# Softmax attention layers: three PSUM banks for the row maxima, one for the projections, and later turns of the values

## The diff under test

The blocks of the maxima rotate through three banks (3, 4, 7) where they had two. The turned maxima ("mr0" to "mr3") no longer take a turn in that rotation: they go to the late ring, bank 1, between the turned values. All projections, the gate or the rebuilds of the experts share bank 0 one after the other; bank 7's ring is gone. In layer 2 the eight rebuilds, which were done in pairs over two banks, are done one by one in bank 0. A ring is now counted in the order of the plan (`ring.order`) in place of the order of a list of names.

The copy of the turned maxima and the copy of the attended values move from VectorE to ScalarE. The maxima of a group are planned one step sooner (LAST_MAX 8 for 7), the copy of the attended values 1.6 steps later and their turn and division 2.5 steps later. The steps of norm, projections, gate and output get new times.

```diff
-LAST_MAX = 7
+LAST_MAX = 8
...
-            L.mturns = len(L.maxes) + 1
+            L.mturns = len(L.maxes)
...
         def pe_max_rows(pe, L, b, g):
-            n, view = max_rows_view(L, b, g)
-            pe.wait_ge(L.mx_free.sem, L.mx_free.at(START, n + 1 - len(L.MX)))
+            view = max_rows_view(take(pe, L, b, f"mr{g}"))
...
-        def dve_max_rows(dve, L, b, g):
-            n, view = max_rows_view(L, b, g)
-            dve.wait_ge(L.mx_full.sem, L.mx_full.at(START, n + 1))
-            dve.wait_ge(L.nmrow.sem, L.nmrow.at(b, 16 * max(g - 1, 0)))
-            dve.tensor_copy(L.nmT[:, g % 2, :], view).then_inc(L.mx_free.sem, 1)
+        def act_max_rows(act, L, b, g):
+            view = max_rows_view(there(act, L, b, f"mr{g}"))
+            act.wait_ge(L.nmrow.sem, L.nmrow.at(b, 16 * max(g - 1, 0)))
+            emptied(L, f"mr{g}", act.copy(L.nmT[:, g % 2, :], view))
...
-        def dve_attended(dve, L, b, g):
-            dve.wait_ge(L.p_free.sem, L.p_free.at(b, (g + 1) * L.slots))
-            dve.tensor_copy(L.oT[:], bank[2][:]).then_inc(L.po_free.sem, 1)
+        def act_attended(act, L, b, g):
+            act.wait_ge(L.p_free.sem, L.p_free.at(b, (g + 1) * L.slots))
+            act.copy(L.oT[:], bank[2][:]).then_inc(L.po_free.sem, 1)
...
                     steps += [(begin - LAST_MAX + 2.0, "max_rows", g, 0, b),
+                              (begin - LAST_MAX + 2.6, "copy_rows", g, 0, b),
                               (begin - LAST_MAX + 2.9, "send_rows", g, 0, b),
-                              (end + 0.6, "attended", g, 0, b), (end + 2.1, "turn", g, 0, b),
-                              (end + 2.9, "divide", g, 0, b)]
+                              (end + 2.2, "attended", g, 0, b), (end + 4.6, "turn", g, 0, b),
+                              (end + 5.4, "divide", g, 0, b)]
...
         def layer0():
-            L = attention_plan(0, True, ["xnT", "q", "logit"], [f"pt{g}" for g in range(NG)] + ["aT", "out"],
-                               [bank[3], bank[4]], [bank[5], bank[6]], 10, float(HD) ** -0.5, copies=NHALF,
-                               second=["k", "v", "rank"])
+            L = attention_plan(0, True, ["xnT", "k", "q", "v", "logit", "rank"], [f"pt{g}" for g in range(NG)] + ["aT", "out"],
+                               [bank[3], bank[4], bank[7]], [bank[5], bank[6]], 10, float(HD) ** -0.5, copies=NHALF)
...
-                    (-46.0, "center", 0), (-43.5, "scale", 0), (-42.2, "norm", 0), (-41.5, "copy_norm", 0),
-                    (-40.2, "k", 0), (-39.3, "split_k", 0), (-38.3, "split_k_rest", 0),
-                    (-39.2, "q", 0), (-38.4, "split_q", 0), (-37.0, "v", 0), (-36.2, "add_v", 0),
+                    (-48.0, "center", 0), (-44.0, "scale", 0), (-42.0, "norm", 0), (-41.3, "copy_norm", 0),
+                    (-40.0, "k", 0), (-39.2, "split_k", 0), (-37.6, "split_k_rest", 0),
+                    (-38.0, "q", 0), (-37.3, "split_q", 0), (-36.0, "v", 0), (-35.2, "add_v", 0),
...
-                        (-30.0 + 3 * i, "rebuild", i), (-29.2 + 3 * i, "differ", i), (-28.3 + 3 * i, "square", i))] + [
+                        (-30.0 + 1.6 * e, "rebuild", e), (-29.4 + 1.6 * e, "differ", e), (-28.5 + 1.6 * e, "square", e))] + [
```

More of the change, by code:

```diff
@@ L107, in __init__, with count @@
         self.bank, self.names, self.full, self.done = bank, names, full, done
+        self.order = None
     def number(self, name):
         return self.names.index(name)
+    def count(self, signal, b, name, plus):
+        if self.order is None:
+            return signal.at(b, self.number(name) + plus)
+        return signal.at(Batch(0, 0), self.order[b.index, name] + plus)
 def causal_score_blocks():
@@ L228, in signal, with attention_plan @@
             return made_now
-        def attention_plan(n, causal, early, late, mx_banks, st_banks, p_ring, scale, biased=False, copies=1,
-                           second=()):
+        def attention_plan(n, causal, early, late, mx_banks, st_banks, p_ring, scale, biased=False, copies=1):
             L = Layer()
@@ L270, in attention_plan @@
             L.kd = nc.dram_tensor(f"k_parts{n}", [NPART, HD, H, T], BF16, kind="Internal").ap()
-            common_signals(L, n, early, late, second)
+            common_signals(L, n, early, late + [f"mr{g}" for g in range(NG)])
             s = lambda name, k, before=0: signal(name, n, k, before)
@@ L290, in attention_plan, with common_signals @@
             return L
-        def common_signals(L, n, early, late, second=()):
+        def common_signals(L, n, early, late):
             s = lambda name, k, before=0: signal(name, n, k, before)
@@ L302, in common_signals @@
             rings = [L.early, L.late]
-            if second:
-                rings.append(Turns(bank[7], second, s("second_full", len(second), 1), s("second_done", len(second), 1)))
             L.rings = rings
@@ L323, in there @@
             t = turns(L, name)
-            eng.wait_ge(t.full.sem, t.full.at(b, t.number(name) + 1))
+            eng.wait_ge(t.full.sem, t.count(t.full, b, name, 1))
             return t.bank
@@ L368, in dve_scale @@
             dve.wait_ge(L.stat.sem, L.stat.at(b, 2 * NT))
-            dve.wait_ge(L.early.full.sem, L.early.full.at(b, 0))
+            if b.index >= 2:
+                there(dve, L, whole(b.index - 2), "xnT")
             if L.sorted is not None:
@@ L485, in store_max_rows @@
         def store_max_rows(eng, L, b, g):
-            eng.wait_ge(L.mx_free.sem, L.mx_free.at(START, L.max_turn[b.index, g, "rows"] + 1))
+            ready(eng, L, b, f"mr{g}")
             eng.dma_start(copy_of(L.Qx, b)[KMAX:P, g * HG:(g + 1) * HG, :],
@@ L682, in act_step @@
                 act_exp(act, L, b, g, i)
+            elif what == "copy_rows":
+                act_max_rows(act, L, b, g)
+            elif what == "attended":
+                act_attended(act, L, b, g)
             elif what == "send_rows":
@@ L696, in dve_step @@
                 dve_max(dve, L, b, g, i)
[L697 to L700, removed]
             elif what == "divide":
@@ L765, in lay_out, with filled @@
                     steps += [(begin - LAST_MAX + 2.0, "max_rows", g, 0, b),
+                              (begin - LAST_MAX + 2.6, "copy_rows", g, 0, b),
                               (begin - LAST_MAX + 2.9, "send_rows", g, 0, b),
-                              (end + 0.6, "attended", g, 0, b), (end + 2.1, "turn", g, 0, b),
-                              (end + 2.9, "divide", g, 0, b)]
+                              (end + 2.2, "attended", g, 0, b), (end + 4.6, "turn", g, 0, b),
+                              (end + 5.4, "divide", g, 0, b)]
                 steps += [(n * NG * S + at, what, 0, i, b) for at, what, i in own(n)]
             L.steps_in_time = sorted(steps, key=lambda step: step[0])
-            turns_taken = [(b.index, g, "rows" if what == "max_rows" else i)
-                           for _, what, g, i, b in L.steps_in_time if what in ("max", "max_rows")]
-            L.max_turn = {key: n for n, key in enumerate(turns_taken)}
+            maxes = [(b.index, g, i) for _, what, g, i, b in L.steps_in_time if what == "max"]
+            L.max_turn = {key: n for n, key in enumerate(maxes)}
+            taken = [(b.index, filled(what, g, i)) for _, what, g, i, b in L.steps_in_time]
+            for ring in L.rings:
+                ring.order = {key: n for n, key in enumerate(key for key in taken if key[1] in ring.names)}
+                assert len(ring.order) == NBATCH * len(ring.names)
+        def filled(what, g, i):
+            if what in ("turn", "max_rows", "hidden", "rebuild"):
+                return {"turn": f"pt{g}", "max_rows": f"mr{g}", "hidden": f"h{i}", "rebuild": f"r{i}"}[what]
+            return {"norm": "xnT", "turn_att": "aT", "choice": "merit"}.get(what, what)
         def load(sp, L, dst, src):
@@ L777, in load @@
             L.loads += 1
[L779 to L823, removed]
         def routed_plan(L, n, experts, top, ups):
@@ L1879, in layer2 @@
         def layer2():
-            L = attention_plan(2, True, ["xnT", "q", "h0"] + [f"r{e}" for e in range(0, E2, 2)] + ["loss"],
+            L = attention_plan(2, True, ["xnT", "k", "q", "v", "h0", "h1"] + [f"r{e}" for e in range(E2)] + ["loss"],
                                ["pt0", "pt1", "pt2", "a", "pt3", "aT", "out"],
-                               [bank[3], bank[4]], [bank[5], bank[6]], 10, float(HD) ** -0.5,
-                               copies=NHALF, second=["k", "v", "h1"] + [f"r{e}" for e in range(1, E2, 2)])
+                               [bank[3], bank[4], bank[7]], [bank[5], bank[6]], 10, float(HD) ** -0.5, copies=NHALF)
             s = lambda name, k, before=0: Signal(sem(f"{name}2"), k, before)
@@ L1941, in pick @@
                 def pick(b):
-                    sp.wait_ge(L.late.full.sem, L.late.full.at(b, 0))
-                    settle(sp)
+                    if b.index:
+                        there(sp, L, whole(b.index - 1), "out")
```

(40 more changed lines are left out.)

66 lines of the change are left out of this document (32 added, 34 removed).

## The program it belongs to

```python
xn = _layernorm(x, axis=-1)
x = x + _L0_attn_ref(xn, ...) + _L0_ffn_ref(xn, ...)     # causal softmax; 16 experts, best 4 of each row
xn = _layernorm(x, axis=-1)
x = x + _L1_attn_ref(xn, ...) + _L1_ffn_ref(xn, ...)     # linear attention; best 1 of 8 experts
xn = _layernorm(x, axis=-1)
x = x + _L2_attn_ref(xn, ...) + _L2_ffn_ref(xn, ...)     # causal softmax; 8 rebuilds, least loss of each batch
xn = _layernorm(x, axis=-1)
x = x + _L3_attn_ref(xn, ...) + _L3_ffn_ref(xn, ...)     # full softmax with bias; best 2 of 8 experts
# each softmax attention:
w = softmax(mask(q @ k.T * scale)); a = w @ v
```

## The kernel as it stood

| what | value |
|---|---|
| time, median of 3 runs | 3093.67 us (3091.43 to 3107.04) |
| the profiled execution: its time, its span | 3095.74 us, 3093.9 us |
| mean granted TensorE clock | 0.919 of full |
| busy: TensorE, weight loads, VectorE, ScalarE, GpSimd | 82%, 51%, 53%, 40%, 19% |
| attention of layer 0, layer 2, layer 3 (roughly, by the busy times of 50 us stretches) | 0 to 640 us, 1720 to 2340 us, 2350 to 3090 us |

### Profiler output for the unedited kernel

How to read it: one execution, slowest core, us unless ns; L and a number is a source line. 1 busy time by engine, 2 the same in 40 slices (tenths; PEclk the granted TensorE clock), 3 DMA queues, 4 the chain that set the end, 5 groups by cost and what they waited for, 6 DMA issues and landing times. The chain is left out here.

```text
span 3093.9 us, 46048 instructions
## 1 busy us (share of the span) xinstructions
PE 2525.4 (82%) x16331; PEld 1590.1 (51%) x16466; DVE 1633.7 (53%) x4008; ACT 1235.5 (40%) x2270; POOL 585.9 (19%) x594
## 2 busy tenths in 40 slices
PE   3677777778988489999889478887885999999997
PEld 2344444458878256666678134444443555555553
DVE  6566666620000255555423576666665666666663
ACT  0233333434444323324022144444451555555555
POOL 3423222200000645544000411111100000000000
PEclk6799889989999689999989599989997999999999
DMA  3211222046666201000055211111202111111011
GB/s 107 69 56 56 66 64 65 29 136 198 192 199 188 68 20 26 25 22 14 8 171 169 57 46 47 53 50 55 55 18 79 42 47 47 47 42 36 29 41 29
DMA packets 117396, 214.10 MB, mean 69 GB/s; under 512 B 21000, under 2 KB 90161, under 8 KB 110257
## 3 DMA queue, kind: packets, MB, share of 16 engines
q1 hardware_dynamic: 104048, 186.88, 20.2%
q0 software_dynamic: 10240, 20.99, 2.4%
q10 hardware_dynamic: 2880, 3.28, 0.4%
HBM read 158.50 MB, written 51.40 MB: 68 GB/s over the span
## 5 line engine op out<-in xcount | busy, mean ns | idle before, releaser
L530 DVE TENSOR_REDUCE arena<-bank 128x1 f32<-128x512 f32 (+3 forms) x1216 | 781.8, 658 | 549.8 <-PE bank L520 306.2
L599 ACT ACTIVATE arena<-bank 128x512 f32<-128x512 f32 x640 | 372.6, 597 | 632.0 <-PE bank L589 541.2
L506 PE MATMUL bank<-arena 125*128 125x512 bf16 (+3 forms) x1536 | 472.8, 346 | 156.2 <-DVE arena L530 101.6
L599 ACT ACTIVATE arena<-bank,arena 128x512 f32<-128x512 f32 x512 | 339.8, 687 | 326.5 <-PE bank L584 119.9
L577 PE MATMUL bank<-arena 128*128 128x512 bf16 (+3 forms) x1401 | 402.6, 334 | 43.2 <-ACT arena L599 25.2
L614 PE MATMUL bank<-arena 128*32 128x512 f32 (+3 forms) x3072 | 337.8, 529 | 0.8 <-ACT arena L599 0.8
L577 PEld LDWEIGHTS bank<-arena 128*128 128x128 bf16 x1536 | 138.5, 100 | 343.7 <-ACT arena L599 165.0
L506 PEld LDWEIGHTS bank<-arena 125*128 125x128 bf16 x1536 | 142.8, 102 | 301.8 <-DVE arena L530 171.0
L963 POOL DMA_INDIRECT back_rows<-sorted_out,back_now x160 | 154.6, 966 | 560.8 <-issue 260.1
L1198 ACT ACTIVATE arena<-bank,arena 128x256 f32<-128x256 f32 x320 | 132.1, 471 | 194.0 <-PE bank L1248 193.9
L1344 DVE TENSOR_TENSOR arena<-bank,arena 128x256 f32<-128x256 f32 x80 | 34.0, 424 | 325.2 <-PE bank L1043 325.2
(11 more groups left out here) (250 smaller groups left out, 3649.1 us busy)
## 6 DMA issues: line engine op xcount, KB each, us to landing
arena<-in_L_ffn_w SPq DMA_DIRECT2D x80, 578.0 KB, 4.0
arena<-k_parts SPq DMA_DIRECT2D x48, 576.0 KB
arena<-q_parts SPq DMA_DIRECT2D x48, 576.0 KB
arena<-in_L_ffn_w SPq DMA_DIRECT2D x24, 768.0 KB, 4.6
arena<-sorted_in SPq DMA_DIRECT2D x104, 128.0 KB, 2.4
sorted_out<-arena SPq DMA_DIRECT2D x104, 128.0 KB, 4.0
k_parts<-arena SPq DMA_DIRECT2D x24, 384.0 KB
q_parts<-arena SPq DMA_DIRECT2D x72, 128.0 KB
```

The lines of the kernel that those rows point to most:

```text
L506: ins = pe.matmul(mx[:, k * w:(k + 1) * w], Qx[0:KMAX, h, q * P:(q + 1) * P], Kx[0:KMAX, h, 0:w], start=(k == 0 or not L.causal), stop=not ...
L530: dve.reduce_max(L.mx[:, g % 2, q, heads[0]:heads[-1] + 1], mx[:, 0:w * len(heads)].rearrange("p (j k) -> p j k", k=w), AX.X).then_inc(L.m ...
L599: act.activation(L.probs[:, n % L.PR, 0:w], st[:, 0:w], ACT.Exp, scale=L.scale).then_inc(L.st_free.sem, 1)
```

## Timing with the edit

The kernel now needs 2.1% less time.

The changed kernel takes 3034.4 us (median; 3030.8 to 3040.9) where the kernel before took 3100.6 us on the same chips: a ratio of 0.979, 95% interval 0.9773 to 0.9807, or 66 us. The profiled execution has a span of 3038.7 us for 3093.9 us.

What follows compares the result with a forecast made beforehand. The prediction took TensorE to set the pace, with idle time in layers 0 and 2 to win. It summed 68 + 20 - 24 = 64 us off 3093.7, about 3030 us, range 2975 to 3082.

Steps and rivals of the forecast that it cites:

- the largest term of the sum: Maxima, all layers: two thirds of TensorE's 101.6 us wait for reductions to free a bank would go, 68 us.
- TensorE sets the pace and its idle time is what can be won: Softmax layers: TensorE works 38.7, 40.7 and 44.5 of 50 us in layers 0, 2, 3; idle in 0 and 2 is winnable.
- A third bank, with the turned maxima out of its rotation: Maxima: TensorE runs one block further ahead while a norm or split holds VectorE; 68 of 101.6 us go.
- The later turn and ScalarE's copy take away 20 of 26 us: Turn of the attended values, layer 0: 20 of the 26.1 us TensorE waits for VectorE's copy would go.
- VectorE's copies add nothing of their own: Every group: VectorE loses copies of 684 and 405 ns, already counted in the reductions' delay, so no separate gain.
- k, q and v through one bank cost 24 us: Projections: q waits for both passes over k; 1 us of new waits for each of 24 batches, 24 us.
- The strongest way to a slower kernel: Projections and rebuilds in one bank: TensorE queues at hand-overs, 5 us a batch, 120 us lost, about 3125 us; slower 0.07.

## Looking back

### Why the prediction was right

The time forecast was 3030 us, 64 less than before, and the change took 3034, 66 less. That it came so near is luck: the largest term of the sum was put down to the wrong part, and its errors cancelled.

**The main cause of the 66 us is that TensorE waits less for VectorE, and it is the moves of work and of steps that do this, not the bank swap.** With two banks for the maxima, two for the projections and the old early times, the four late moves alone (turned maxima out of the rotation, copies on ScalarE, maxima one step sooner, values turned later) took 0.969 of the time before, 95 us less. TensorE's wait for the reductions of the maxima was 33.4 us there for 101.6, and its idle time ahead of the turn of the values 3.9 for 35.1. With the new times of norm, projections, gate and rebuilds (the early times) as well it was still 0.970. Swapping a projection bank for a third bank of maxima then raised it to 0.979, 28 us of the gain given up: 46 us lost by the one projection bank, some 17 won back by the third bank.

**TensorE sets the pace and its idle time is what can be won: right.** It worked 2522 us after and 2525 before, and its idle time fell from 568 to 517 us. Layers 0 and 2 gave 65 of the 78 us won inside the layers, layer 3 gave 13, as the forecast had it. The granted clock rose from 0.919 to 0.928 in the mean, and 4 us less busy time is all that TensorE shows of it.

**"A third bank, with the turned maxima out of its rotation, takes away two thirds of the 101.6 us in which TensorE waits for the reductions, 68 us": the step that failed.** The wait fell further than that, to 6.0 us. But without the third bank, all else changed, it was 39 us, and the time 3052 us for 3034, with intervals that overlap. So the last 33 us of that wait bought some 17 us. In all, the third bank took 52 us of idle time away ahead of the maxima, and 46 came up elsewhere: ahead of the scores it rose from 50 to 84 us, nearly all of it in layer 0, ahead of the turn of the maxima from 56 to 69. (That this turn had 25 us in the kernel before is another matter: the later copy of the values alone brought it to 67.) The turn needs VectorE to have finished the group, and no number of banks makes it finish sooner; that last sentence is read from the code and the waits, not tried alone. The prediction took the name of a wait (a bank not yet free) for its cause (an engine behind with its queue).

**"The later turn and ScalarE's copy take away 20 of 26 us": the wait went, and the later turn alone cost time.** With the late times alone the turn's wait in the whole kernel fell from 29.6 to 1.8 us and the kernel took 32 us more, and TensorE's wait for the reductions rose from 101.6 to 123.3 us. In the plan VectorE's copy then stood just ahead of the last reduction, which is the likely reason. The maxima one step sooner put the reduction ahead of the copy again: they had no term in the prediction and were worth 47 us on top of that (78.4 us of that wait). Whether they gain anything without the later turn was not tried.

**"VectorE's copies add nothing of their own": wrong.** Moving the 96 pairs to ScalarE was worth 54 us with two banks and 19 us in the changed kernel. They were counted as part of the reductions' delay. But with three banks the wait for the reductions is 6 us with either engine's copies, and with two banks it differs by 11 us (44.0 to 33.4). A larger part is read at the turn of the values: there TensorE waited 22.2 us (8.5 with three banks) for VectorE's copy of the turned maxima, which holds the late bank, and not at all for ScalarE's.

**"k, q and v through one bank cost 24 us": right in kind, too small.** The second projection bank, put back with two banks for the maxima, took 46 us off. The wait of k and q for VectorE's passes is 23.4 us, as forecast. The sum left out the rebuilds, which wait 13.9 us where the second bank leaves them no wait, and the start of layer 2, where nothing else fills the gaps: there the changed kernel needs 44.7 us from the first turned rows to the first maxima, and 33.3 with two banks for the maxima and two for the projections. The granted clock is 0.50 there, 1.2 GHz, and two of the rebuilds' matmuls take 2.07 us, where two 512-column f32 matmuls of layer 2 take 1.02 us at 1.00 in the kernel before. With the second bank the same eight rebuilds run without a wait, the clock rises to 1.00 among them, and they take 9.1 us for 22.5. The Trainium skill, page "TensorE: Matmul & The Clock Gate", Part 1, states that 1.2 GHz is the default and that activity releases it; the trace agrees, as TensorE had stood idle for 25.7 us before this stretch, and with the second bank the clock rose after TensorE had begun to work without a gap.

**The strongest way to a slower kernel, 120 us lost by the projections' bank, did not come.** Its mechanism was real, at 46 us for 24 batches, and the gain it was set against was larger than thought.

**How the errors cancelled.** In the one order tried, the third bank and the way out of the rotation gave 44 us where 68 were forecast, and the later turn with ScalarE's copies gave 22 where 20 were (32 lost, 54 won). The maxima one step sooner gave 47 where nothing was forecast, and the one projection bank took 46 where 24 were. So 24 us too many on the banks for the maxima and 22 too few on the projections' bank stand against 47 left out.

**Why the terms don't add.** The early times alone took 60 us off the kernel before, the late moves alone 95, both 93. The wait for the reductions says why, as far as it goes: 101.6 us before, 60.1 with the early times, 33.4 with the late moves, 44.1 with both. They seem to relieve the same thing: what VectorE is late by can be taken away only once, whether by less work, better places in its queue, or a bank more for TensorE to run ahead in. This is a reading of the waits, not tried by itself.

What stays open: how the 95 us of the late moves divide in any other order than the one tried (later turn +32, one step sooner -47, out of the rotation -26, copies -54), which of the early times makes the 60 us, and where the 35 us of the projection bank's price lie that are not at the start of layer 2. The fastest kernel measured, 3006 us, keeps two banks for the projections.

### What to carry to other kernels

A wait that ends when a buffer comes free says who is late, not that a buffer is missing. Before spending a bank on it, look at what the late engine does just ahead of its release, and move that work or its place in the queue. When a bank is taken from another use, price that use in the emptiest stretch too, such as the start of a stage, where one bank makes two engines alternate. And when a change has several parts that ease one wait, its total says nothing of its parts: one of them may be costing part of the gain.

### What the runs showed of the hardware

In layer 0, once or more in most batches, ScalarE and VectorE start again together 2 to 5 us after the TensorE instructions that their order waits for. The changed kernel at 387 to 392 us, in order of time:

```profile
387.28 0.38 PE L525 MATMUL bank<-mask_q,identb 128*128 128x512 bf16 x1
...
391.13 1.08 ACT L601 ACTIVATE arena<-bank 128x512 f32<-128x512 f32 x2 [4.42 <-remote]
391.18 0.69 DVE L535 TENSOR_REDUCE arena<-bank 128x1 f32<-128x512 f32 x1 [3.63 <-remote]
391.78 0.13 PEld L579 LDWEIGHTS bank<-arena 128*128 128x128 bf16 x2 [4.46 <-ACT arena L601]
```

The reduction waits for the matmul that ended at 387.66 and starts at 391.18. Such gaps stand in the kernel before too, at VectorE's copy of the values (a start at 200.26 us after 2.18 us of idle time, and 2.13 to 2.15 us at 344.77, 416.22 and 488.19). In the first batch they are longer, up to 12.87 us in the changed kernel. Between 100 and 580 us they add up to 45.0 us of VectorE's idle time and 62.9 of ScalarE's, and before, up to 600 us, to 27.6 and 46.9. In the steady parts of layers 2 and 3 none is over 1.2 us. During the attention of layer 0 GpSimd scatters rows by indirect DMAs; in layer 2 it fetches rows by indirect DMAs, and there the gaps are missing. What holds the engines was not tried, and stays open; so does whether the idle time that the third bank moved to the scores of layer 0 has to do with it.
